# Where PE stands at a step's change in two selective scans: `LATE = 1` to `LATE = 0`

## The edit

One constant: the sum for state 0 is issued in its own turn, in place of one turn later together with that for state 1. In the order of PE's program this puts the two banks of sums for state 0, and their wait for `y_added`, ahead of the spreading for state 8.

```diff
     LAG = 7
-    LATE = 1
+    LATE = 0
     T = 3 * groups
```

## What the kernel has to compute

```python
def step(h, inp):                       # layer 1; layer 0 is alike
    dt, Bt, Ct, ut = inp
    dA = jnp.exp(dt[..., None] * A[None])
    h = h * dA + dt[..., None] * Bt[:, :, None, :] * ut[..., None]
    y = jnp.einsum('bkdn,bkn->bkd', h, Ct)      # the sum over the 16 states
    return (h, y)
...
out_y = ys + Ds * xs
y = out_y[:, 0] + inv_y[:, 0] + tr(out_y[:, 1]) + tr(inv_y[:, 1])
```

## The kernel as it stood

| what | value |
|---|---|
| time, median of 3 | 14786.2 us |
| the profiled execution's own time | 14774.88 us |
| span of that execution | 14772.9 us |
| busy: PE / VectorE / ACT / GpSimd | 74% / 82% / 47% / 73% |
| granted TensorE clock, mean | 0.866 of full speed |
| product `b` of l0s on VectorE (L829), 1248 times | 1494.8 us busy, 127.0 us idle before it, 90.3 of it for PE `l0s_psB` |
| product `b` of l1s on VectorE (L829), 1872 times | 1620.7 us busy, 197.1 us idle before it, 124.5 of it for PE `l1s_psB` |
| product `p` of l0s on GpSimd (L791), 1536 times | 3582.0 us busy, 66.7 us idle before it |
| product `p` of l1s on GpSimd (L791), 2304 times | 3857.7 us busy, 118.6 us idle before it |

### Its profile

How to read it: one execution, slowest core, us unless ns; L and a number is a source line. 1 busy time by engine, 2 the same in 40 slices (tenths; PEclk the granted TensorE clock), 3 DMA queues, 4 the chain that set the end, 5 groups by cost and what they waited for, 6 DMA issues and landing times. The chain is left out here.

```text
span 14772.9 us, 150709 instructions
## 1 busy us (share of the span) xinstructions
PE 10947.0 (74%) x35368; PEld 5487.2 (37%) x35368; DVE 12177.3 (82%) x11196; ACT 6885.5 (47%) x8815; POOL 10832.3 (73%) x5784
## 2 busy tenths in 40 slices
PE   6637777777777777777677777777777777777967
PEld 3322222222222222225433333333333333457736
DVE  2339999999999999955699999999999999633367
ACT  6544444444444444444444544444444444422445
POOL 0019999999999999900599999999999999500600
PEclk7769999999999999967889999999999999875967
DMA  3337777877777777744466666666666666445341
GB/s 104 107 102 190 191 196 191 199 192 191 195 191 197 190 198 191 184 141 110 143 189 186 188 186 188 187 188 187 188 188 187 186 187 189 160 101 169 91 115 62
DMA packets 1052471, 2483.20 MB, mean 168 GB/s; under 512 B 290545, under 2 KB 389113, under 8 KB 1033793
## 3 DMA queue, kind: packets, MB, share of 16 engines
q1 hardware_dynamic: 1051585, 2473.51, 61.2%
HBM read 2234.26 MB, written 238.73 MB: 167 GB/s over the span
## 5 line engine op out<-in xcount | busy, mean ns | idle before, releaser
L791 POOL TENSOR_TENSOR l1s_p<-l1s_h,l1s_c 128x704 f32<-128x704 f32 x2304 | 3857.7, 1725 | 118.6 <-PE l1s_psY L630 111.9
L791 POOL TENSOR_TENSOR l0s_p<-l0s_h,l0s_c 128x1024 f32<-128x1024 f32 x1536 | 3582.0, 2354 | 66.7 <-PE l0s_psY L630 61.3
L630 PE MATMUL l1s_psY<-l1s_p,l1s_ident 128*128 128x512 f32 (+1 forms) x9216 | 3439.1, 508 | 121.0 <-DVE l1s_yacc L855 89.4
L630 PE MATMUL l0s_psY<-l0s_p,l0s_ident 128*128 128x512 f32 x6144 | 3194.6, 654 | 121.5 <-DVE l0s_yacc L855 110.0
L722 ACT ACTIVATE l1s_a<-l1s_dt,l1s_A 128x704 f32<-128x704 f32 x2304 | 1955.2, 849 | 2533.3 <-DVE l1s_h L844 2527.2
L722 ACT ACTIVATE l0s_a<-l0s_dt,l0s_A 128x1024 f32<-128x1024 f32 x1536 | 1713.3, 1116 | 2530.5 <-DVE l0s_h L844 2515.0
L630 PEld LDWEIGHTS l1s_psY<-l1s_p,l1s_ident 128*128 128x128 f32 x9216 | 1726.8, 207 | 1715.3 <-issue 1391.6
L844 DVE TENSOR_TENSOR_SCAN l0s_h<-l0s_a,l0s_h,l0s_b 128x1024 f32<-128x1024 f32 x936 | 2170.0, 2337 | 0.0
L844 DVE TENSOR_TENSOR_SCAN l1s_h<-l1s_a,l1s_h,l1s_b 128x704 f32<-128x704 f32 x1248 | 2061.2, 1670 | 0.0
L630 PEld LDWEIGHTS l0s_psY<-l0s_p,l0s_ident 128*128 128x128 f32 x6144 | 1260.7, 209 | 1548.2 <-issue 1254.2
L829 DVE TENSOR_TENSOR l1s_b<-l1s_du,l1s_psB 128x704 f32<-128x704 f32 x1872 | 1620.7, 866 | 197.1 <-PE l1s_psB L620 124.5
(11 more groups left out here) (311 smaller groups left out, 14765.4 us busy)
## 6 DMA issues: line engine op xcount, KB each, us to landing
l1s_c<-bc SPq DMA_DIRECT2D x2304, 352.0 KB, 3.8
l0s_c<-bc SPq DMA_DIRECT2D x3072, 256.0 KB, 4.3
l1s_brow<-bc SPq DMA_DIRECT2D x432, 352.0 KB, 4.9
l0s_brow<-bc SPq DMA_DIRECT2D x576, 256.0 KB, 5.3
signs<-l0a_sg SPq DMA_DIRECT2D x32, 768.0 KB, 9.7
l0b_S<-signs SPq DMA_DIRECT2D x16, 1536.0 KB, 11.6
a<-l2b_A SPq DMA_DIRECT2D x16, 1536.0 KB, 5.6
l2c_A<-a SPq DMA_DIRECT2D x32, 768.0 KB, 9.2
```

The lines of the kernel that those rows point to most:

```text
L630: mm = nc.tensor.matmul(psY[:, x:y], ident[:], p[:, n % PB, x:y], start=(n == 0), stop=(n == N - 1))
L791: nc.gpsimd.tensor_tensor(p[:, n % PB, :], h[:, n, :], c_[:, i % CB, :], ALU.mult).then_inc(p_made, 1)
```

## Timing with the edit

The kernel now needs 1.4% more time.

The changed kernel took 14989.67 us (median of 4 runs, 14984.9 to 15002.0) against 14785.28 us for the kernel before: 204 us more, a ratio of 1.0141 with a 95% interval of 1.0128 to 1.0154. The profiled execution took 15002.0 us (span 15000.0), 227 us over the one of before. From its first scan instruction to its last addition the first scan grew from 5191.1 to 5334.1 us (+143.0) and the second from 5553.1 to 5634.2 us (+81.1); together that is 224 of the 227 us.

A forecast was written before the change was run, and what follows sets the result against it. The prediction took VectorE and GpSimd as almost always busy, GpSimd setting most of the first scan's pace. Adding 38 us there and 15 us in the second scan to 14786 gave 14839; it predicted 14838 us, between 14782 and 14930.

The forecast's parts named there:

- The side: Whole kernel: slower by over 0.2%, given a chance of 0.64.
- a wait of 1.2 us: First scan, VectorE's product for state 8: about 1.2 us added per step, from a range of 0.7 to 1.7 us.
- 0.8 us of it: First scan: some 0.8 us covered by waits that go and GpSimd's pace, leaving 0.4 us in 96 steps, 38 us.
- all but 0.1 us: Second scan: a net of 0.1 us stays in each of 144 steps, 15 us.
- a third of a row: PE's sum of state 0: four matmuls, a third of 6.80 us, so 2.3 us at the least.
- a reserve: First scan, VectorE: 89.2 us in 70 waits for a spread row, about 0.9 us a step over 96 steps.
- the engine that sets most of the pace: First scan: GpSimd waited only 1.9 us for a scanned state, so its own work sets most of the pace.
- such as 1.48 us in one row: Second scan, VectorE's wait ahead of state 10: shrinks or goes, as PE's queue afterwards is no longer.

## Review

### Why the prediction was wrong

It forecast 14838 us (its own sum says 14839), 53 us more, and at most 14930; the time was 14990, 204 us more. The side was right and so was the cause it named: the sum of state 0, with its wait for VectorE's addition, now stands ahead of the spreading for state 8, and VectorE waits for that row.

**Main cause.** VectorE's wait ahead of its product for state 8 went from nothing to 2.03 us in each of 96 steps and 1.35 us in each of 144, which is 389 us. With the wait for the addition placed ahead but the spreading still in front of the sums, the time was 14805 us, 15 us over the kernel before (interval -0.01% to +0.18%): the order of spreading and sum is what costs. With a second sum put in the way the time rose by another 379 us, to 15369.

**The steps that failed.** For a step of the first scan the prediction took a wait of 1.2 us and let 0.8 us of it be covered, by other waits that go and by GpSimd's pace; for the second scan it let all but 0.1 us be covered. Measured, 2.03 us were added and 0.53 covered (a step grew by 1.50), and 1.35 us added and 0.79 covered (a step grew by 0.56). Over 96 and 144 steps the wait that was set too small makes 80 us of the miss of some 170 us in the profiled executions, the cover of the first scan that was set too large 26 us, and the second scan 66 us.

**The wait was mis-sized.** The prediction gave the wait of the first scan 0.7 to 1.7 us; it was 2.03. It set the sum of state 0 at 2.3 to 3.25 us, the lower end as a third of a row in which twelve matmuls take 6.80 us. In that very row the first four, which are this sum, take 3.4 us: the clock granted over them was 0.59, and 1.00 over the eight behind them. Over all steps the sum took 3.16 us in the first scan already before the change, and 3.45 us after it; in the second scan 1.87 and 2.34 us. The increase goes with the idle stretch ahead of the sum: the spreading had cut it in two, 2.62 and 1.80 us, and the change joined the parts to 4.92 us. The granted clock over one such sum after the change was 0.56, against 1.00 later in the step. The Trainium skill says the same in "TensorE: Matmul & The Clock Gate", Part 1: an array that has been idle runs at 1.2 GHz, a busy one at 2.4 GHz; the trace agrees, with 3.42 us for a sum behind 4.92 us of idleness and 3.60 us for the next two. Putting an unused copy of the spreading back into the gap, with the real one still behind the sum, gave 49 us back (14941 us), so the longer idle stretch is about a quarter of the loss and the order about three quarters.

**Less was covered than assumed.** The prediction read the 89.2 us that VectorE lost in waits for a spread row, 0.9 us a step, as a reserve. They are time lost, and most of it did not go: of the idle time ahead of VectorE's products in the first scan, 0.67 us a step stood at state 6 before and 0.88 us after. It also took GpSimd as the engine that sets most of the pace, because GpSimd almost never waited for a scanned state. It did not ask what GpSimd's products need otherwise: their buffers come free through PE's sums, and PE reaches the sum of state 14 only behind the step-size matmul, which waits until VectorE has made its product for state 4. In the trace after, GpSimd starts its product for state 2 a median of 0.17 us after that sum ends (1.39 us before, in the first scan) and idles 1.93 us ahead of it. A late VectorE thus holds GpSimd back through PE. With GpSimd's products halved, so that it paces nothing, the kernel before took 14661 us: all that GpSimd's load had cost it was 129 us, 0.9%. With both orders timed that way the order alone costs 287 us, so GpSimd's load hid 83 us of it.

**The account.** In the profiled executions: 389 us of new wait ahead of state 8; at state 10 56 us went (0.21 x 96 + 0.25 x 144), at state 0 50 us (0.10 x 96 + 0.28 x 144), state 6 added 14 us, and a small `tensor_scalar` of VectorE's at each change of tile, which ended only when GpSimd ran dry, took 90 us less in all (137.9 to 47.8). That leaves 207 us of the 224 us by which the two scans grew. Of the 17 us left, about 10 are VectorE's scans and products, on the whole a few ns longer each, and the rest are small waits.

**The second scan was written off.** The prediction put 15 us on it, with the wait ahead of state 10 to set against the new one, such as 1.48 us in one row. That wait averages 0.27 us over all 144 steps, against 1.35 us of new wait at state 8; the row was one of the eleven above 1.4 us. The second scan in fact grew by 81 us.

### What to carry to other kernels

In an engine that works in program order, put what another engine will ask for next ahead of work that waits, and ahead of long work: PE's wait for the addition cost 15 us with only the short spreading behind it and 204 us with a sum ahead of that spreading. When two engines both look full, measure what each costs the other by making one of them light; that an engine seldom waits for the other directly does not say that it sets the pace, as the two can be tied through buffers that a third one frees. Take a recurring wait, and the length of the work behind it, from the average over all steps and not from one row, do not divide a merged row evenly over its parts, and look for hidden waits in small instructions that last microseconds.

### What the runs showed of the hardware

VectorE's `tensor_scalar` on 128 x 64 elements took 0.20 us with GpSimd idle, but 8.1 to 12.7 us in 14 of its 16 executions inside the loops of the kernel before, and all 16 ended about 0.05 us after GpSimd's first gap began. It did not get in between GpSimd's back-to-back instructions: in one execution that lasted 8.28 us, four further GpSimd instructions of about 1.7 us each started while it was held up. With GpSimd's products halved it took 0.6 us. The time is counted as VectorE busy, so no wait shows in the profile. The Trainium skill, "SBUF — State Buffer", "SBUF: two separate sides", has the two engines share a port pair that one instruction locks for its whole length, whichever of GpSimd's and certain of VectorE's starts first, so that the other fully blocks. The trace agrees that VectorE blocks; it blocked here not for one instruction of GpSimd's but for as many as followed without a gap. That the port pair is the reason was not tested by a run.

GpSimd's gaps were useful here: in the changed kernel, whose GpSimd idles at state 2 of each step, this instruction took 90 us less (47.8 us in all).
